# Last cross attention with its keys on partitions and the maximum as a query row

### What is the reference?

```python
qh = (q @ Wq.T).reshape(N, S_, HEADS, HEAD_DIM).transpose(0, 2, 1, 3)
kh = (k @ Wk.T).reshape(N, S_, GROUPS, HEAD_DIM).transpose(0, 2, 1, 3)
vh = (v @ Wv.T).reshape(N, S_, GROUPS, HEAD_DIM).transpose(0, 2, 1, 3)
kh = jnp.repeat(kh, GROUP_HEADS, axis=1)
vh = jnp.repeat(vh, GROUP_HEADS, axis=1)
score = jnp.einsum('bhqd,bhkd->bhqk', qh, kh) / math.sqrt(HEAD_DIM)
attn = jax.nn.softmax(score, axis=-1)
out = jnp.einsum('bhqk,bhkd->bhqd', attn, vh)
out = out.transpose(0, 2, 1, 3).reshape(N, S_, EMBED)
return out @ Wfc.T + bfc
```

### Which lines change?

The scores are computed twice. One pass, with queries on partitions, serves the row maximum alone. The negative maximum is transposed and added as a ninth row to the queries, against a row of ones in the keys; the second pass has the keys on partitions, so its exponential needs neither a bias nor a transpose before the value matmul. The values carry a column of ones, which gives the sums; sums and values are transposed back, and the division comes last. Consecutive matmuls go to different row groups (scores) or column groups (values) of 32. A step covers one batch, two query heads and all four groups of a tile: sixteen steps in place of 128 units, over a ring of three pairs of PSUM banks. Both tiles' weights are loaded and projected ahead, and a block that transposes the attended values is added. Where only added lines are shown, they replace the loop of units.

```diff
-        self.bank = [ctx.enter_context(nc.psum_tensor(f"bank{i}", [P, HALF], F32)) for i in range(8)]
+        self.psum = ctx.enter_context(nc.psum_tensor("banks", [P, 8 * HALF], F32))
+        self.bank = [self.psum[:, i * HALF:(i + 1) * HALF] for i in range(8)]
...
+    HEADS = 2
+    STEPS = TILES * B * R // HEADS
+    SLOTS = 4
+    ROWS = HD + 1
+    RING = 3
...
-        self.wqk = a.take(DC, self.R + 1, P)
+        self.wqk = a.take(self.TILES, DC, self.R + 1, P)
...
+    def step_at(self, h):
+        i, rest = divmod(h, B * self.HEADS)
+        b, half = divmod(rest, self.HEADS)
+        return i, b, half * self.HEADS
...
+        placed = work.take(NT, self.HKV, 32)
+        shift = work.take(2, self.HEADS, QT, P)
+        powers = work.take(2, self.G, QT, self.HEADS * S)
...
+        order = [("scores", j) for j in range(self.SLOTS)]
+        for h in range(self.STEPS):
+            for j in range(self.SLOTS):
+                if h + 1 < self.STEPS:
+                    order.append(("scores", self.SLOTS * (h + 1) + j))
+                order.append(("turned", self.SLOTS * h + j))
+        ring = {item: n for n, item in enumerate(order)}
...
+                pool.memset(placed[:, :, :, self.HD:self.ROWS], 1.0).then_inc(p.sem, 1)
...
+                def claim(item):
+                    n = ring[item]
+                    if n >= self.RING:
+                        kind, k = order[n - self.RING]
+                        pe.wait_ge(maxed if kind == "scores" else powered, k + 1)
+                    return n % self.RING
+                def scores(h, j):
+                    i, b, first = self.step_at(h)
+                    slot, r, pair = claim(("scores", self.SLOTS * h + j)), first + j // 2, j % 2
+                    for qt in range(QT):
+                        for n in range(2):
+                            g = 2 * pair + n
+                            rows = slice(32 * g, 32 * g + self.ROWS)
+                            mm = pe.matmul(bank[2 * slot + n][:, qt * S:(qt + 1) * S],
+                                           queries[rows, i, r, b * S + qt * P:b * S + (qt + 1) * P],
+                                           keys[rows, i, b * S:(b + 1) * S], start=True, stop=True)
+                    mm.then_inc(scored, 1)
+                def scores_T(h, j):
+                    i, b, first = self.step_at(h)
+                    slot, kt, pair = claim(("turned", self.SLOTS * h + j)), j // 2, j % 2
+                    if j == 0:
+                        pe.wait_ge(shifted, h + 1)
+                    for n in range(2):
+                        g = 2 * pair + n
+                        rows = slice(32 * g, 32 * g + self.ROWS)
+                        mm = pe.matmul(bank[2 * slot + n][:, :].rearrange("p (r q) -> p r q", q=S),
+                                       keys[rows, i, b * S + kt * P:b * S + (kt + 1) * P],
+                                       queries[rows, i, first:first + self.HEADS, b * S:(b + 1) * S],
+                                       start=True, stop=True)
+                    mm.then_inc(scored_T, 1)
+                def turn_max(h):
+                    pe.wait_ge(maxed, self.SLOTS * (h + 1))
+                    if h >= 3:
+                        pe.wait_ge(out_done, h - 2)
+                    for n in range(self.HEADS * QT):
+                        mm = pe.transpose(turn_bank[:, n * P:(n + 1) * P], shift[:, h % 2, n // QT, n % QT, :],
+                                          core.ident[:, :])
+                    mm.then_inc(turned_max, 1)
+                def values(h):
+                    i, b, _ = self.step_at(h)
+                    pe.wait_ge(powered, self.SLOTS * (h + 1))
+                    if h >= 1:
+                        pe.wait_ge(sums_copied, h)
+                    for kt in range(QT):
+                        for g in range(self.G):
+                            mm = pe.matmul(values_bank[32 * g:32 * g + 32, :], placed[:, b * QT + kt, i * self.G + g, :],
+                                           powers[:, h % 2, g, kt, :], start=(kt == 0), stop=(kt == QT - 1))
+                    mm.then_inc(attended_ready, 1)
+                def turn_out(h, after):
+                    pe.wait_ge(sums_copied, h + 1)
+                    pe.wait_ge(shifted, after + 1)
+                    if h >= 1:
+                        pe.wait_ge(out_done, h)
+                    sums = attn.masked[:, h % 2, :, :].rearrange("p r q -> p (r q)")
+                    for n in range(self.HEADS * QT):
+                        mm = pe.transpose(turn_bank[:, n * P:(n + 1) * P], sums[:, n * P:(n + 1) * P],
+                                          core.ident[:, :])
+                    mm.then_inc(out_turned, 1)
...
+                for j in range(self.SLOTS):
+                    scores(0, j)
+                for h in range(self.STEPS):
+                    turn_max(h)
+                    for j in range(self.SLOTS):
+                        if h + 1 < self.STEPS:
+                            scores(h + 1, j)
+                        scores_T(h, j)
+                        if j == 1 and h >= 2:
+                            turn_out(h - 2, h)
+                    if h == 0:
+                        pe.wait_ge(p.sem, p.at("ones"))
+                    else:
+                        values(h - 1)
+                values(self.STEPS - 1)
+                for h in range(self.STEPS - 2, self.STEPS):
+                    turn_out(h, self.STEPS - 1)
...
+                def powers_of(h, j):
+                    n = ring[("turned", self.SLOTS * h + j)]
+                    kt, pair = j // 2, j % 2
+                    act.wait_ge(scored_T, self.SLOTS * h + j + 1)
+                    if h >= 2:
+                        act.wait_ge(attended_ready, h - 1)
+                    act.activation(powers[:, h % 2, 2 * pair:2 * pair + 2, kt, :],
+                                   self.pair_of(core, n % self.RING).rearrange("p (g q) -> p g q", g=2),
+                                   ACT.Exp).then_inc(powered, 1)
+                def copy_sums(h):
+                    act.wait_ge(attended_ready, h + 1)
+                    if h >= 2:
+                        act.wait_ge(out_turned, h - 1)
+                    act.activation(attn.masked[:, h % 2, :, :].rearrange("p r q -> p (r q)"), values_bank[:, :],
+                                   ACT.Copy).then_inc(sums_copied, 1)
...
+                def row_max(h, j):
+                    n = ring[("scores", self.SLOTS * h + j)]
+                    head, pair = j // 2, j % 2
+                    dve.wait_ge(scored, self.SLOTS * h + j + 1)
+                    if h >= 2:
+                        dve.wait_ge(turned_max, h - 1)
+                    dve.tensor_reduce(shift[:, h % 2, head, :, :].rearrange("p q (g e) -> p g q e", e=32)
+                                      [:, 2 * pair:2 * pair + 2, :, 0],
+                                      self.pair_of(core, n % self.RING).rearrange("p (g q k) -> p g q k", g=2, k=S),
+                                      AX.X, ALU.max, negate=True).then_inc(maxed, 1)
+                def shift_queries(h):
+                    i, b, first = self.step_at(h)
+                    q = queries[:, i, first:first + self.HEADS, b * S:(b + 1) * S]
+                    dve.wait_ge(turned_max, h + 1)
+                    dve.tensor_tensor(q, turn_bank[:, :].rearrange("p (r q) -> p r q", q=S), q,
+                                      ALU.add).then_inc(shifted, 1)
...
+                def normalise(h):
+                    i, b, first = self.step_at(h)
+                    out = turn_bank[:, :].rearrange("p (n e) -> p n e", e=32)
+                    dve.wait_ge(out_turned, h + 1)
+                    dve.reciprocal(inverse, out[:, :, self.HD]).then_inc(inverted, 1)
+                    dve.wait_ge(inverted, h + 1)
+                    to = attended.rearrange("p t (n r d) -> p t n r d", r=self.R, d=self.HD)
+                    per_head = QT * self.G
+                    for r in range(self.HEADS):
+                        at = slice(r * per_head, (r + 1) * per_head)
+                        last = dve.tensor_tensor(
+                            to[:, b * QT:(b + 1) * QT, i * self.G:(i + 1) * self.G, first + r, :],
+                            out[:, at, 0:self.HD].rearrange("p (q g) d -> p q g d", q=QT),
+                            inverse[:, at].rearrange("p (q g) -> p q g", q=QT).unsqueeze(3)
+                            .to_broadcast([P, QT, self.G, self.HD]), ALU.mult)
+                    last.then_inc(out_done, 1)
...
+                for j in range(self.SLOTS):
+                    row_max(0, j)
+                for h in range(self.STEPS):
+                    shift_queries(h)
+                    for j in range(self.SLOTS):
+                        if h + 1 < self.STEPS:
+                            row_max(h + 1, j)
+                        if j == 1 and h >= 2:
+                            normalise(h - 2)
```

(155 more changed lines are left out.)

### What does the profiler show before the change?

How to read it: one execution, slowest core, us unless ns; L and a number is a source line. 1 busy time by engine, 2 the same in 40 slices (tenths; PEclk the granted TensorE clock), 3 DMA queues, 4 the chain that set the end, 5 groups by cost and what they waited for, 6 DMA issues and landing times. The chain is left out here.

```text
span 3632.4 us, 34856 instructions
## 1 busy us (share of the span) xinstructions
PE 2542.9 (70%) x9657; PEld 1611.5 (44%) x9660; DVE 1952.4 (54%) x4723; ACT 1168.5 (32%) x2877; POOL 558.4 (15%) x504
## 2 busy tenths in 40 slices
PE   0000068881259997777569977788789997999997
PEld 0000046550136575444355544455566665554554
DVE  8999966657845533545531136766522223364541
ACT  4323413222234322333321013454302222354531
POOL 6766600003010001111010000000011121000000
PEclk6555565555579998889866567888889998899987
DMA  2110000000000001000110001000000100000000
GB/s 91 46 46 27 19 1 1 1 0 30 33 24 9 9 0 42 12 18 6 24 35 0 0 0 35 0 9 9 0 19 26 39 13 6 16 1 1 1 1 12
DMA packets 90203, 60.38 MB, mean 17 GB/s; under 512 B 48323, under 2 KB 86164, under 8 KB 89749
## 3 DMA queue, kind: packets, MB, share of 16 engines
q1 hardware_dynamic: 90100, 59.15, 5.6%
HBM read 58.08 MB, written 1.05 MB: 16 GB/s over the span
## 5 line engine op out<-in xcount | busy, mean ns | idle before, releaser
L224 PE MATMUL bank<-work 128*128 128x256 f32 (+4 forms) x1552 | 480.6, 441 | 54.5 <-POOL work L2381 37.8
L733 DVE SCALAR_TENSOR_TENSOR work<-work 128x256 f32<-128x256 f32 x640 | 449.8, 781 | 5.3 <-DVE work L733 3.7
L224 PEld LDWEIGHTS bank<-work 128*128 128x128 f32 (+3 forms) x1552 | 298.8, 222 | 136.6 <-issue 107.3
L283 PE MATMUL bank<-ident,probs 128*128 128x128 f32 x1484 | 280.0, 315 | 96.0 <-DVE probs L271 72.9
L770 PE MATMUL bank<-ident,work 128*128 128x128 f32 x32 | 6.0, 376 | 460.8 <-DVE work L751 460.8
L710 POOL TENSOR_TENSOR work<-work 128x768 f32<-128x768 f32 x128 | 307.3, 2401 | 111.8 <-ACT work L662 102.0
L283 PEld LDWEIGHTS bank<-ident,probs 128*128 128x128 f32 x1484 | 187.2, 163 | 237.4 <-DVE probs L271 170.3
L425 POOL TENSOR_SCALAR norm_rstd<-norm_moments 128x1 f32<-128x1 f32 x96 | 24.5, 256 | 1702.3 <-DVE norm_moments L414 1702.1
L254 ACT ACTIVATE probs<-bank,neg_max 128x256 f32<-128x256 f32 x384 | 178.7, 470 | 219.9 <-DVE neg_max L230 219.9
L262 DVE RECIPROCAL inv_sum<-row_sum 128x2 f32<-128x2 f32 x388 | 64.5, 166 | 320.2 <-ACT probs L254 318.0
L292 ACT ACTIVATE probs_T<-bank 128x512 f32<-128x512 f32 (+1 forms) x388 | 220.1, 567 | 47.1 <-PE bank L283 47.1
(11 more groups left out here) (397 smaller groups left out, 4442.2 us busy)
## 6 DMA issues: line engine op xcount, KB each, us to landing
work<-in_L_attn_w_qkv SPq DMA_DIRECT2D x8, 2048.0 KB, 7.4
weights_even<-in_L_ffn_w_gate SPq DMA_DIRECT2D x16, 192.0 KB, 2.6
weights_even<-in_L_ffn_w_up SPq DMA_DIRECT2D x16, 192.0 KB, 3.7
weights_even<-in_L_ffn_w_down SPq DMA_DIRECT2D x8, 384.0 KB, 4.5
weights_even<-in_L_ffn_w SPq DMA_DIRECT2D x2, 1024.0 KB
weights_odd<-in_L_attn_Wo SPq DMA_DIRECT2D x1, 2048.0 KB
weights_odd<-in_L_attn_Wq SPq DMA_DIRECT2D x8, 256.0 KB
weights_even<-in_L_xattn_W_o SPq DMA_DIRECT2D x8, 256.0 KB, 2.7
```

The lines of the kernel that those rows point to most:

```text
L224: mm = pe.matmul(out[:, qt, 0:n], q[:, qt * P:(qt + 1) * P], k[:, 0:n], start=(i == 0), stop=(i == len(parts) - 1))
L283: mm = pe.transpose(self.turn_bank[u % 2][:, at:at + P], self.probs[:, u % 2, qt, kt * P:(kt + 1) * P], self.ident[:, :])
L733: ins = dve.scalar_tensor_tensor(total[:, t, :], weights[:, k, a, :], x_chunk[:, k, t, a:a + 1], total[:, t, :], ALU.mult, ALU.add)
```

### How fast was the old version?

| what | value |
|---|---|
| time, median of 3 runs | 3646.78 us (3641.6 to 3646.99) |
| span of the profiled execution | 3632.4 us |
| the sublayer, first projection to last value copy | 3098 to 3501 us of the span |
| its two attention stretches | 3126 to 3304 and 3326 to 3503 us |
| PE busy, whole span | 2542.9 us (70%) |
| DVE busy, whole span | 1952.4 us (54%) |
| ACT busy, whole span | 1168.5 us (32%) |
| mean granted TensorE clock, whole span | 0.767 |

### Did it help?

The kernel now needs 3.1% less time.

The changed kernel takes 3532.33 us (median of 4 runs, 3526.14 to 3534.79) against 3646.89 us: a ratio of 0.9687, with a 95% interval of 0.9673 to 0.9701, or 114.6 us less. The prediction named 3505 us, between 3450 and 3590.

The account below looks back on a forecast made before the run. TensorE was taken as the bound: 10.5 + 1.3 us and about 1.2 us of waits make 13 us a step, 208 for sixteen; with 14 us, 222 replaces 356, giving 3513 us. It named 3505, between 3450 and 3590.

Parts of the forecast that it names:

- TensorE bounds the stretch, and in series the new work would take as long as the old: Attention stretches: TensorE sets the pace; without overlap sixteen steps would take 357 us, as much as now.
- Two matmuls at a time: Score and value matmuls in different row or column groups: two run at once on average, 10.5 us a step, not 21.0.
- the sum: Time of a step: TensorE 10.5 + 1.3 us plus about 1.2 us of waits, 13 us; 208 us for sixteen.
- The clock: Sixteen steps: matmuls priced at the upper clock, the attention stretches before having run at a granted 0.96.
- the way to the other side: Sixteen steps: no overlap of groups, or a lower clock from TensorE's waits; 22 us each, about 3662 us; slower 0.12.
- VectorE and ScalarE are not the limit: In each step: VectorE needs some 7 us and ScalarE about 5 us, so neither sets the pace.
- 14 us for the turn, fill and drain, and pads: Around the steps: turn of the attended values, fill and drain and larger pads add about 14 us.
- the first condition: Sixteen steps: the row or column groups do not overlap, 22 us a step.
- the second: Sixteen steps: TensorE's waits drop the clock to its lower level; the forecast gave the same 22 us a step.

### Why was the prediction right, and where two of its steps were off?

**The cause of the gain is that matmuls in different row and column groups ran at once.** For the score matmuls (row groups) a run shows it: the same instructions with all of them sent to one row group, which leaves out the other groups' scores, took 3779.75 us, against 3532.33 as changed. That is 137 us more than the kernel before (3642.87 us beside that run), where the change gained 115. So at the clock that was granted, fewer and larger steps gained nothing without it. For the value matmuls (column groups) the trace alone shows it: sixteen records in 3.64 us, which in series at the lower clock are 13.6 us. This part is large too: with the score matmuls over all 128 rows, so one after the other, and the clock at 1.00, the kernel took 3557.4 us, still 82 less than before (3639.07 beside it); the 78 us estimated below for the value matmuls would be nearly all of that.

| score matmuls | clock in the steps | sixteen steps, us | kernel, us |
|---|---|---|---|
| four row groups, 9 rows (the change) | 0.57 | 248.5 | 3532.33 |
| four row groups, 32 rows | 0.98 | 167.0 | 3464.31 |
| one row group, 9 rows | 0.54 | 504.3 | 3779.75 |
| one row group, 32 rows | 0.56 | 484.6 | 3773.46 |
| all 128 rows, one after the other | 1.00 | 272.0 | 3557.4 |

- *TensorE bounds the stretch, and in series the new work would take as long as the old.* Right. TensorE was busy for 239.6 of the 248.5 us of the sixteen steps. With the score matmuls in series at a clock of 1.00 the steps took 272 us with the values still overlapped; the values in series would add 16 x (6.8 - 1.9) = 78 us, an estimate from 0.43 us for a record of 512 columns, together 350, near the 356 us of the two attention stretches before. No run put the values in series.
- *Two matmuls at a time.* Near the mark for the scores, too few for the values. Four value records run together, and sixteen take 3.64 us where four rounds of one record each would be 3.4 us at that clock; that the two records of a matmul share a group did not hold back the next group. With 32 rows a group and the clock at 0.98, a step took 10.4 us where the sum had 13. TensorE waited for 1.0 of them (1.2 in the sum) and was busy for 9.4: values 1.9 (the sum had 3.5), transposes 1.3, which leaves 6.2 for the scores (7.0 in the sum). With all 128 rows the same subtraction leaves 13.5 us, so 2.2 score matmuls ran at a time on average. The code may be a reason: a slot holds two of the four groups, and the slots of the two passes that stand side by side hold the same two; no run changed that order.
- *The clock.* This is the term that was mis-sized. The sum priced a step at the upper clock, as the stretch had run at 0.96; the prediction named the lower one only as the way to the other side. It came true: 0.57. The steps took 248.5 us instead of the 208 of the sum. Contracting over all 32 rows of each group, of which 23 hold zeros, brought the clock back to 0.98 and the kernel to 3464.31 us, so the lower clock cost 81.5 us in the steps and 68 us of the kernel's time. The kernel's gain is smaller mostly because the sublayer behind ran at 0.71 and took 103.7 us there, 92.2 in the changed kernel. The two errors have opposite signs: overlap better than assumed (-41 us at the upper clock), clock worse (+81.5 us). That they partly cancel is luck.
- *VectorE and ScalarE are not the limit.* Right: busy for 97.6 and 74.8 us of the 248.5, or 6.1 and 4.7 us a step where 7 and 5 were named. One reduction of 1,024 elements took 1.22 us.
- *14 us for the turn, fill and drain, and pads.* Right in part. The turn of the attended values took 6.0 us. Terms that the sum did not have came beside it: the unchanged output projection took 9.0 us more, because it ran at 0.50 after the steps, the sublayer started 7.0 us later, the two projections took 5.6 us less (44.2 for 49.75), and the untouched sublayer behind took 11.4 us less at a higher clock. With the turn they come to +5 us.
- *The way to the other side, about 3662 us, if the groups do not overlap or the clock drops.* Neither condition alone was enough as far as the runs go: with the lower clock the kernel is at 3532, with serial score matmuls at the upper clock at 3557. Both together gave 3780. With the values in series too, the estimate of 78 us above would put the upper clock at about 3635, hardly a gain. The 22 us a step were the price of the first condition; by the sum's own terms the second was 2 x 11.8 + 1.2 = 24.8 us a step, and 15.5 were measured.

Why the clock stayed down is shown in part. Idle time, which the prediction named, doesn't explain it: TensorE was busy for 5.00 of 5.00 us at 0.50; with one group of 32 rows the clock fell from 0.99 to 0.50 with TensorE busy for 4.53 and then 5.00 of 5.00 us. The kernel before fell to 0.50 as well behind the wait at its first stretch's start, and was back at 1.00 some 15 us later; the changed kernel was not. Bunching of the value matmuls is not the whole of it either: with them split in two halves the clock was 0.59 and the time 3535.52 us. In the five kernels of the table the clock stood high with 32 rows in each of four groups and with all 128 rows, and low with 9 rows in each of four groups or with one group alone. But the kernel before ran its score matmuls on 8 rows of one group at 0.96, between full-array transposes and values every 2.8 us; so the rows are not all of it, and how the mix counts stays open.

The Trainium skill, "TensorE: Matmul & The Clock Gate", What's actually happening, says that the clock is set by how busy TensorE has been; the trace does not agree with that alone: the clock stayed at 0.50 with TensorE busy for 5.00 of 5.00 us.

### What carries over to other kernels?

Price small matmuls that go to different row or column groups as running side by side, here nearly four at a time for the values and about two for the scores, and lay out neighbouring instructions so that they do. Full-array work between them is dear: four transposes ahead of each score slot brought the kernel to 3586.97 us, 55 more, their own time included. Then read the granted clock of that very stretch, because a faster schedule of small matmuls can lose the upper clock. Where the unused rows of a group are zeros, try letting the matmul contract over them: it took the same columns and brought 68 us here with four groups, but next to nothing with one (3773.46 us with 32 rows, 3779.75 with 9).

### What did the runs show of the hardware that was not expected?

- The granted clock changed with the rows that the score matmuls name, even where those hold zeros: 0.57 with 9 rows in each of four groups, 0.98 with 32.
- Score matmuls of 32 rows in one group gave a clock of 0.56, the same number of columns over 128 rows 1.00.
- A sublayer that was not touched took 92.2 us at a mean clock of 0.81 behind the changed kernel's steps and 107.2 us at 0.69 with the values in two halves; its instructions were the same, only what ran ahead of it and when it started differed.
